# Self-attention of 16 heads: scores twice, the second time turned, in place of turned exponentials

**Profiler page.** How to read it: one execution, slowest core, us unless ns; L and a number is a source line. 1 busy time by engine, 2 the same in 40 slices (tenths; PEclk the granted TensorE clock), 3 DMA queues, 4 the chain that set the end, 5 groups by cost and what they waited for, 6 DMA issues and landing times.

```text
span 2135.4 us, 41096 instructions
## 1 busy us (share of the span) xinstructions
PE 1979.0 (93%) x14188; PEld 1292.9 (61%) x14188; DVE 1407.9 (66%) x1973; ACT 1299.4 (61%) x2133; POOL 1168.7 (55%) x1145
## 2 busy tenths in 40 slices
PE   6899999899997759999999999999999999987888
PEld 2655444555453544676666776677666776665866
DVE  4577674578884964777677677757767777654513
ACT  2477775377775852776677676747667676653311
POOL 3778885778783000476575675637566576571000
PEclk9999999999998859999999999999999999997659
DMA  8622325734422451000000000200000000002000
GB/s 298 177 59 53 63 95 191 193 84 97 87 42 90 156 206 40 9 9 7 0 7 7 7 7 0 87 8 9 0 7 7 7 7 7 0 0 98 1 0 10
DMA packets 63571, 119.44 MB, mean 56 GB/s; under 512 B 7900, under 2 KB 48111, under 8 KB 57711
## 3 DMA queue, kind: packets, MB, share of 16 engines
q1 hardware_dynamic: 63474, 118.19, 19.4%
HBM read 95.89 MB, written 22.28 MB: 55 GB/s over the span
## 4 chain that ended last, share of the span: by engine, by line
PE 72%; DVE 4%; ACT 3%; issue 2%; DMA 1%; ACTq 0%; SPq 0%; DVEq 0%
PE proj_bank L1252 23%; PE turn_bank L1341 12%; PE score_bank L1328 8%; PE proj_bank L1328 4%; PE proj_bank L1141 3%; PE score_bank L1101 2%; PE turn_bank L1126 2%; PE score_bank L1203 2%; PE turn_bank L1123 1%; PE score_bank L1369 1%; PE score_bank L1444 1%; PE proj_bank L420 1%; PE turn_bank L1492 1%; PE turn_bank L1238 1%; ACT RX L866 1%
## 5 line engine op out<-in xcount | busy, mean ns | idle before, releaser
L729 POOL TENSOR_TENSOR RV<-RV,RS 128x512 f32<-128x512 f32 x480 | 612.7, 1276 | 67.1 <-ACT RS L913 30.1
L1593 DVE CUSTOM_DVE_ANT_0 RS<-score_bank,RS 128x1024 bf16<-128x1024 f32 x256 | 306.8, 1216 | 106.5 <-PE score_bank L1101 103.1
L1845 DVE TENSOR_TENSOR RS<-RS,turn_bank 128x1024 f32<-128x1024 f32 (+1 forms) x288 | 314.0, 1155 | 56.1 <-PE turn_bank L1272 56.1
L729 POOL TENSOR_TENSOR RV<-RS 128x512 f32<-128x512 f32 x32 | 41.1, 1283 | 512.9 <-ACT RS L913 512.9
L913 ACT ACTIVATE RS<-RS 128x1024 f32<-128x1024 f32 (+1 forms) x288 | 288.8, 1003 | 5.2 <-DVE RS L1845 4.4
L1341 PE MATMUL turn_bank<-RS,RV 128*64 128x256 f32 x2176 | 257.8, 386 | 7.0 <-DVE OA L1834 7.0
L954 ACT ACTIVATE RS<-score_bank 128x1024 f32<-128x1024 f32 x192 | 179.4, 952 | 102.7 <-DVE WA L1822 52.0
L1252 PE MATMUL proj_bank<-RK,RX 128*128 128x128 f32 x2048 | 240.7, 276 | 1.1 <-issue 1.1
L1252 PEld LDWEIGHTS proj_bank<-RK,RX 128*128 128x128 f32 x2048 | 236.1, 192 | 9.0 <-issue 7.3
L1252 PE MATMUL proj_bank<-RX,RK 128*64 128x512 f32 x1024 | 230.3, 592 | 2.0 <-ACT RK L901 1.2
L1820 DVE TENSOR_TENSOR WA<-score_bank,WA 128x1024 f32<-128x1024 f32 (+1 forms) x160 | 178.8, 1118 | 63.4 <-PE score_bank L1328 57.9
(11 more groups left out here) (272 smaller groups left out, 3289.7 us busy)
## 6 DMA issues: line engine op xcount, KB each, us to landing
RX<-ctx_dram SPq DMA_DIRECT2D x32, 512.0 KB, 4.8
key_parts<-RK SPq DMA_DIRECT2D x32, 384.0 KB, 4.0
RS<-key_parts SPq DMA_DIRECT2D x32, 384.0 KB, 4.7
RX<-ctxT_dram SPq DMA_DIRECT2D x8, 1024.0 KB, 10.0
RS<-mask_dram SPq DMA_DIRECT2D x8, 1024.0 KB, 7.3
RS<-maskT_dram SPq DMA_DIRECT2D x8, 1024.0 KB, 6.5
RS<-key_parts SPq DMA_DIRECT2D x32, 256.0 KB, 4.7
context_normed<-RX SPq DMA_DIRECT2D x16, 512.0 KB, 3.7
```

Of the source, the lines that this page charges most:

```text
L729: pool.tensor_tensor(acc[:, u, :], bank_c(u, 0) if n == 1 else acc[:, u, :], bank_c(u, n), ALU.add)\
L1593: dve.tensor_tensor_reduce(unread[:, i % 2, :], [WIDE0, WIDE1][i % 2][:, :], maskb[:, t, c * 1024:(c + 1) * 1024], 1.0, NEG, ALU.add, ALU. ...
L1845: dve.tensor_tensor(x, x, TP[0][:, S:2 * S].unsqueeze(1).broadcast_to(list(x.shape)), ALU.add)\
```

**Old kernel.**

| | before |
|---|---|
| median of 3 runs | 2137.98 us (2136.27 to 2140.62) |
| the profiled execution's own time | 2137.17 us |
| its span | 2135.4 us |
| TensorE busy | 1979.0 us, 93% |
| VectorE busy | 1407.9 us, 66% |
| ScalarE busy | 1299.4 us, 61% |
| GpSimd busy | 1168.7 us, 55% |
| TensorE on the chain of waits | 72% of the span |

**Task.**

```python
x = x + _L1_attn_ref(_layernorm(x), Wq, bq, Wk, bk, Wv, bv, Wo, bo)

q = (x @ Wq + bq).reshape(b, s, N_GROUPS, GROUP_SIZE, D_H)
q = jnp.transpose(q, (0, 2, 3, 1, 4))
k = jnp.transpose((x @ Wk + bk).reshape(b, s, N_GROUPS, D_H), (0, 2, 1, 3))
v = jnp.transpose((x @ Wv + bv).reshape(b, s, N_GROUPS, D_H), (0, 2, 1, 3))
scores = jnp.einsum('bghqd,bgkd->bghqk', q, k) / jnp.sqrt(jnp.float32(D_H))
mask = ((i - CONTEXT_LEN)[:, None] >= j[None, :]) | (i[:, None] < j[None, :])
att = jax.nn.softmax(jnp.where(mask, -1000000000.0, scores), axis=-1)
out = jnp.einsum('bghqk,bgkd->bghqd', att, v)
return jnp.transpose(out, (0, 3, 1, 2, 4)).reshape(b, s, D_MODEL) @ Wo + bo
```

**Change tried.** The queries, keys and values are projected into heads that stand 32 rows apart, 16 rows used, one group of heads in each of the four row groups of TensorE (m is the head within a group, b the batch). A first pass of 8 steps makes the scores of four heads by matmuls of 32 rows, on top of the mask, which an identity matmul in bf16 puts into the bank; VectorE reduces them from PSUM to maxima and keeps nothing else. The maxima are turned and added into a spare row of the queries, whose row of the keys is one. A second pass of 8 steps makes the scores again with keys on the partitions; ScalarE takes the exponentials of two heads at a time from PSUM, and they weigh the values as they are. A column of ones in the values gives the sums; these are spread by a matmul, inverted and multiplied in, and the outputs are projected in four parts.

```diff
+        SA = ([S0, S1, S2_, OP], [*TP, *PJ])
+        SW = [[w[:, :].rearrange("p (j k) -> p j k", j=2) for w in ws] for ws in ((WIDE0, WIDE1), (TPW, WIDE2))]
+        SX, SO, SY = TP[0], TP[1], PJ
+        S_STEPS = [(m, b) for m in range(4) for b in range(B)]
...
-            pool.wait_ge(sq_out, DC)
-            for h in range(0, H, 2):
-                s_, g = h % 4, h // 4
-                pool.tensor_tensor(sQ[:, h, :], QTR[:, s_ // 2, :],
-                                   sel16[:, 4 * (s_ % 2) + g:4 * (s_ % 2) + g + 1].broadcast_to([P, B * S]),
-                                   ALU.mult).then_inc(s_q, 1)
+            pool.wait_ge(pa_x, QT * 2 * B)
+            pool.tensor_copy(sident, ident[:, :]).then_inc(s_set, 1)
+            pool.memset(smx, 0.0).then_inc(s_set, 1)
...
-            for t in range(NT4):
-                act.wait_ge(skv_mm, 1 + NT4)
-                act.activation(sV[:, t, :], PJ[1][:, t * 64:t * 64 + 64], ACT.Copy).then_inc(skv_out, 1)
-
-            act.wait_ge(sq_out, DC)
-            for h in range(1, H, 2):
-                s_, g = h % 4, h // 4
-                act.activation(sQ[:, h, :], QTR[:, s_ // 2, :], ACT.Copy,
-                               scale=sel16[:, 4 * (s_ % 2) + g:4 * (s_ % 2) + g + 1]).then_inc(s_qa, 1)
-            for t in range(NT4):
-                for h in range(H):
-                    act.wait_ge(s_nm, t + 1)
-                    seen = (t % QT + 1) * P
-                    act.activation(sS[:, t, h, 0:seen], sS[:, t, h, 0:seen], ACT.Exp, bias=smx[:, t, h:h + 1],
-                                   accum_out=sden[:, t, h:h + 1]).then_inc(s_ex, 1)
-            for c in range(DC):
-                act.wait_ge(s_ot, c + 1)
-                act.activation(sOT[:, c, :], TP[c][:, :], ACT.Copy).then_inc(s_oc, 1)
+            act.wait_ge(skv_mm, 1 + NT4)
+            act.activation(sV.rearrange("p t d -> p (t d)"), PJ[1][:, :], ACT.Copy).then_inc(skv_out, 1)
+
+            def self_out(m):
+                act.wait_ge(s_pv, B * m + B)
+                act.activation(sOT[:, m, :], SO[:, :], ACT.Copy).then_inc(s_oc, 1)
+
+            for n, (m, b) in enumerate(S_STEPS):
+                for w in range(2):
+                    act.wait_ge(s_sc, 2 * n + w + 1)
+                    if n >= 2:
+                        act.wait_ge(s_pv, n - 1)
+                    act.activation(sP[:, n % 2, 2 * w:2 * w + 2, :], SW[0][w][:, :, 0:384], ACT.Exp).then_inc(s_ex, 1)
+                if m and b == 0:
+                    self_out(m - 1)
+            self_out(3)
...
-            for m in range(DC):
+            pe.wait_ge(sw_in, 8 * 16)
+            for m in range(4):
                 for c in range(DC):
-                    mm = pe.matmul(SP_[m][:, :], swq[:, c, m * P:(m + 1) * P], XT[:, c, :],
-                                   start=(c == 0), stop=(c == DC - 1))
+                    mm = pe.matmul(SA[0][m], swq[:, c, m * P:(m + 1) * P], XT[:, c, :], start=(c == 0), stop=(c == DC - 1))
                 mm.then_inc(sq_mm, 1)
             for c in range(DC):
-                mm = pe.matmul(PJ[0][:, :], swk[:, c, :], XT[:, c, :], start=(c == 0), stop=(c == DC - 1))
+                mm = pe.matmul(PJ[0], swk[:, c, :], XT[:, c, :], start=(c == 0), stop=(c == DC - 1))
             mm.then_inc(skv_mm, 1)
             for t in range(NT4):
                 for c in range(DC):
-                    pe.matmul(PJ[1][:, t * 64:t * 64 + 64], XT[:, c, t * P:(t + 1) * P], swv[:, c, :],
+                    pe.matmul(PJ[1][:, t * P:(t + 1) * P], XT[:, c, t * P:(t + 1) * P], swv[:, c, :],
                               start=(c == 0), stop=False)
-                pe.matmul(PJ[1][:, t * 64:t * 64 + 64], ones[0:1, :], sbv, start=False, stop=True).then_inc(skv_mm, 1)
-            pe.wait_ge(sq_out, DC)
-            pe.wait_ge(skv_out, 1 + NT4)
-
-
-            def self_scores(n):
-                t, h2 = divmod(n, H // 2)
-                nb = t % QT + 1
-                if t == 0:
-                    pe.wait_ge(s_q, h2 + 1)
-                    pe.wait_ge(s_qa, h2 + 1)
-                if n >= 3:
-                    pe.wait_ge(s_ev, n - 2)
-                for hh in range(2):
-                    mm = pe.matmul(SP_[n % 3][:, hh * S:hh * S + nb * P], sQ[:, 2 * h2 + hh, t * P:(t + 1) * P],
-                                   sK[:, t // QT * S:t // QT * S + nb * P], start=True, stop=True)
+                pe.matmul(PJ[1][:, t * P:(t + 1) * P], ones[0:1, :], sbv, start=False, stop=True).then_inc(skv_mm, 1)
+
+            def rows(g):
+                return slice(32 * g, 32 * g + 32)
+
+            pe.wait_ge(s_set, 2)
+            for n, (m, b) in enumerate(S_STEPS):
+                bank = SA[n % 2]
+                if n == 0:
+                    pe.wait_ge(sq_out, 4)
+                elif n == 1:
+                    pe.wait_ge(skv_out, 2)
+                else:
+                    pe.wait_ge(s_nm, 4 * (n - 1))
+                for g in range(4):
+                    pe.matmul(bank[g][:, 0:384], sident, smask_q, start=True, stop=False, skip_group_check=True)
+                if n == 0:
+                    pe.wait_ge(skv_out, 1)
+                for t in range(QT):
+                    for g in range(4):
+                        mm = pe.matmul(bank[g][:, t * P:t * P + (t + 1) * P],
+                                       sQ1[rows(g), m, b * S + t * P:b * S + (t + 1) * P],
+                                       sK[rows(g), b * S:b * S + (t + 1) * P], start=False, stop=True, skip_group_check=True)
                 mm.then_inc(s_mm, 1)
 
-
-            steps = NT4 * H // 2
-            for n in range(H):
-                self_scores(n)
-            for n in range(steps):
-                t, h2 = divmod(n, H // 2)
-                nb = t % QT + 1
-                if n + H < steps:
-                    self_scores(n + H)
+            def self_turn(m):
+                pe.wait_ge(s_nm, 4 * len(S_STEPS))
+                if m:
+                    pe.wait_ge(s_q2, m)
+                if m >= 3:
+                    pe.wait_ge(s_rec, m - 2)
+                for t in range(NT4):
+                    mm = pe.matmul(SX[:, t * P:(t + 1) * P], smx[:, m, t, :], ident[:, :], start=True, stop=True)
+                mm.then_inc(s_turn, 1)
+
+            def self_weigh(n):
+                m, b = S_STEPS[n]
                 pe.wait_ge(s_ex, 2 * n + 2)
-                if n >= 2:
-                    pe.wait_ge(s_tc, n - 1)
-                for hh in range(2):
-                    for k in range(nb):
-                        mm = pe.transpose(TP[n % 2][:, (hh * nb + k) * P:(hh * nb + k + 1) * P],
-                                          sS[:, t, 2 * h2 + hh, k * P:(k + 1) * P], ident[:, :])
-                mm.then_inc(s_t, 1)
-                if n >= 1:
-                    self_weigh(pe, n - 1)
-            self_weigh(pe, steps - 1)
-            for c in range(DC):
-                pe.wait_ge(s_on, NT4)
-                pe.wait_ge(s_tc, steps)
+                pe.wait_ge(skv_out, 2)
+                if m and b == 0:
+                    pe.wait_ge(s_oc, m)
+                for k in range(QT):
+                    for g in range(4):
+                        mm = pe.matmul(SO[rows(g), b * S + k * P:(b + 1) * S], sV[:, QT * b + k, 32 * g:32 * g + 32],
+                                       sP[:, n % 2, g, k * S:k * S + S - k * P], start=(k == 0), stop=(k == QT - 1),
+                                       skip_group_check=True)
+                mm.then_inc(s_pv, 1)
+
+            def self_sums(m):
+                pe.wait_ge(s_oc, m + 1)
+                pe.wait_ge(s_q2, min(m + 3, 4))
+                if m:
+                    pe.wait_ge(s_rec, m)
+                pe.matmul(SX, sel32, sOT[:, m, :], start=True, stop=True).then_inc(s_den, 1)
+
+            def self_project(m):
+                pe.wait_ge(s_on, m + 1)
                 for t in range(NT4):
-                    mm = pe.transpose(TP[c][:, t * P:(t + 1) * P], sO[:, t, c * P:(c + 1) * P], ident[:, :])
-                mm.then_inc(s_ot, 1)
-            pe.wait_ge(s_oc, DC)
-            for t in range(NT4):
-                for c in range(DC):
-                    pe.matmul(RB[t][:, 0:D], sOT[:, c, t * P:(t + 1) * P], swo[:, c, :], start=(c == 0), stop=False)
-                pe.matmul(RB[t][:, 0:D], ones[0:1, :], sbo, start=False, stop=True).then_inc(s_y, 1)
+                    mm = pe.matmul(SY[t // 2][:, t % 2 * D:(t % 2 + 1) * D], sOT[:, m, t * P:(t + 1) * P], swo[:, m, :],
+                                   start=False, stop=(m == 3), skip_group_check=True)
+                    if m == 3:
+                        mm.then_inc(s_y, 1)
+
+            self_turn(0)
+            for j in range(2):
+                pe.matmul(SY[j], ones[0:1, :], sbo, start=True, stop=False, skip_group_check=True)
+            for n, (m, b) in enumerate(S_STEPS):
+                pe.wait_ge(s_q2, m + 1)
+                for w in range(2):
+                    if n:
```

(189 more changed lines are left out.)

**Estimate beforehand.** Self-attention was taken as 120 us on the path, its end bound by TensorE at half clock. Projections 17, first pass 22, turning 3, second pass 38, tail 15: together 95, 25 less, 2112 us; 2090 to 2135 with 8 chances in 10.

**Outcome.** Change in run time: -1.1%.

The new kernel takes 2115.83 us (median of 4 runs, 2112.80 to 2118.03) where the one before takes 2138.46 (4 runs, 2136.27 to 2140.62): ratio 0.9893, 95% interval 0.9876 to 0.9910. It is 22.6 us faster. The profiled execution took 2117.15 us, its span is 2115.1 us.

What follows compares the result with a forecast made beforehand.

Steps and rivals of the forecast that it cites:

- all of the self-attention is on the path: Self-attention, first query projection to last addition into x: nothing else runs there, so all 120 us count.
- the end of the old stage is bound by TensorE at half clock doing little: Old self-attention, 2025 to 2040 us: TensorE busy 14.74 of 15 us with only 72 records at clock 0.50.
- What the change gains by: Self-attention: masked query copies, copying of scores and turned exponentials, and small matmuls go; 95 us in place of 120.
- way to the slower side: New self-attention: half clock throughout, short row-group matmuls bound by weight loads; 138 us, ending near 2155; slower given 0.11.
- The projections: New self-attention: projecting queries, keys and values, with the larger weight loads, takes 17 us.
- turning the first maxima: New self-attention, between its two passes over the scores: takes 3 us.
- the tail: End of the new self-attention: two reciprocals of 3.5 us in series with multiplications, projections and additions, 15 us.
- The first pass: New self-attention: VectorE reduces about 2.2 us a step, TensorE near that; 8 steps, 22 us.
- The second pass: New self-attention: TensorE's steps plus 9 us of turns, sums and projections; 30 us, 38 with part at half clock.
- mask and scores: Second scoring of the new self-attention: TensorE takes about 2.6 us a step at full clock.
- row groups overlap: TensorE matmuls: 256 float32 columns take 0.47 us on the full array, 0.24 us on half the rows.

**Why the prediction held, and which of its steps did not.**

**The measured outcome and its main cause.** The change made the kernel 22.6 us faster (2138.46 to 2115.83 us), and the profiles have the gain in the self-attention (127.2 to 103.4 us). The main cause is TensorE's clock. The granted clock over that stage rose from 0.67 to 0.82, so that about 37 us of it were at half clock in place of 84. Two runs show how much this weighs. The old structure, with matmuls 128 columns wide in place of 16 where it weighs the values and with identity matmuls at three places where maxima are reduced, was granted 0.92 and took 2112.9 us, although it still turned every exponential. The new structure with identity matmuls in its own wait was granted 0.90 and took 2109.5. At about equal clocks the stages are 102.2 and 97.9 us: of the 23.8 us some 4 are left to the structure, and a little more if the clocks were the same. In the old structure 68 us less at half clock saved 25.0 us; at that rate the 47 us less of the change are worth some 17 (an estimate).

**That all of the self-attention is on the path** held: no other block computes beside it, and the 79.0 us behind it did not change.

**That the end of the old stage is bound by TensorE at half clock doing little** held. TensorE fell to half clock in waits of 4.3 to 4.6 us for maxima over 16 heads and, doing 16-column matmuls, stayed there from 2008 past 2044. With the weighing matmuls alone made 128 columns wide, the old kernel took 2118.8 us: with more columns in the same number of matmuls a step of turning and weighing went from 2.45 to 1.33 us, because the clock came back. The long wait was not needed for the fall: with it filled the clock fell all the same, and with the turned exponentials left out it fell while TensorE weighed 16 columns at a time without a pause.

**What the change gains by** is the step that failed. The prediction lists the query copies, the copying and the small matmuls as what is taken away, prices the new stage mostly at full clock, and sets this against 120 us of which most were at half clock. That the new stage would get the clock back was assumed and not argued, although the prediction's own way to the slower side, 138 us in place of 95, hung on the clock. What is taken away has its price: the old kernel without turning and copying exponentials took 2113.3 us. But the change puts a second pass of scores, mask matmuls, sums and wider projections in its place, and in us of full clock the stage is 85 before and 85 after (a rough account: with the clock held up it was 94 in the old structure and 88 in the new).

**The terms of the sum.** From the first query matmul to the last addition 95 us were forecast and 94.6 measured, but by terms that cancel, which is luck. The projections took 14.5 us where 17 were forecast; turning the first maxima 3.3 for 3; the tail 13.2 for 15. The first pass took 17.0 for 22: VectorE needed 1.88 us a step in place of 2.2, and TensorE kept ahead of it; but eight steps of 2.2 us are 17.6, so that the larger part of the difference was a margin without a source. The second pass took 46.7 us where 38 were forecast, 30 at full clock and 8 for half clock. Half clock took about 10, by 20 us at 0.50 after a wait for the last maxima and matmuls of one row, so that this part was near. Of the rest, mask and scores took 2.56 us a step at full clock for 2.6, but weighing the values, 0.79 us a step and some 6 us in all, had no term of its own. With the wait filled and the matmuls of one row moved, the kernel took 2109.5 us. Not in the sum either was the wait for the larger constants, 2.25 us where the kernel before waited 0.69 us for ScalarE at that place.

**That row groups overlap** held: 16 records of 32 rows span 0.94 us, and 2.78 with all 128 rows contracted; with all rows contracted in every score matmul the kernel took 2124.3 us. This is as the Trainium skill has it in "TensorEngine Tiling (Array Packing)", Key Properties: different tiles can load weights and multiply in parallel. The longer matmuls cost 17 us at full clock, but only 10.5 us of them arrived in the stage: the clock was back after about 6 us at half clock in place of 20, and half of the 14 us between is 7.

**The way to the slower side**, half clock throughout and 2155 us, did not come: the first pass and the later part of the second pass ran at 1.00.

**What to carry to other kernels.**

Before a stage of short matmuls is rewritten, multiply its length by the granted clock, before and after. Where the products are near each other, as 85 and 85 us here, the clock is the first suspect, and it may be had more cheaply: here by a wider moving operand and matmuls of no use at three places (25 us of the stage with the old structure). Where the clock stays and the product falls, as from 85 to 69 us when the turned exponentials were left out, the gain is work. The product only points; the runs with the clock held decide. A wait of 4 us on TensorE can cost more than itself when what follows runs on at half clock: filling the first of the old kernel's two took 8.4 us out of the stage. And a part that is dropped has to be booked with what takes its place: dropping the turns was worth 25 us at the old clock, and at about equal clocks the whole change was worth some 4.

**What the runs showed of the hardware.**

More columns in the same matmuls made the kernel faster: with 192 weighing records of 128 columns in place of 16 the stage went from 127.2 to 108.0 us.

The profile's busy share does not tell whether the clock comes back. In the new kernel TensorE was busy for 20.00 of 20.00 us from 1976.2 with the clock at 0.50 throughout, on mask, 32-row score, turning and 32-column weighing matmuls; with score matmuls of all 128 rows in their place half clock lasted about 6 us. The Trainium skill, in "TensorE: Matmul & The Clock Gate", What's actually happening, has the clock set by how busy TensorE was of late, with half clock as the state it rests in. The old kernel's two long stretches at half clock agree with it: they began in waits of more than 4 us. The 20 busy us at 0.50 do not, if busy is read as the profile's busy time, nor does the fall from 1.00 to 0.50 at about 2000.8 in the old kernel without turned exponentials, where TensorE was busy for 13.00 of 13 us ahead and 17.00 of 17 us behind; there the measurement decides. It is not the turns that held the clock down in the old kernel: without them it stayed at 0.68 over the stage, and with 128-column weighing beside them it rose to 0.84.

Which property of the new kernel's second pass kept the clock down was not taken apart. The fall at its start came in the two bias matmuls of one row (2.23 us from 1974.04), behind a wait of 2.08 us, and where these matmuls were moved to a later step the clock fell 1.4 us behind them there, with a wait of 1.08 us ahead; no run leaves them out.
